# Where the miscellaneous unit of work stands in TensorE's slot of a cross-attention kernel

## The diff under test

The task now stands ahead of the transposes of the exponentials and the scores. Q projection 0 still comes behind its slot's table product, which is thereby ahead of the transposes too.

```diff
             def slot(u):
-                if u + TLEAD < ALL_UNITS:
-                    e_transposes(u + TLEAD)
-                if u + SLEAD < ALL_UNITS:
-                    scores(u + SLEAD)
                 kind, n, index = misc_task(u - 1)
                 if kind == "o":
...
                     out_project(index, 1)
                 kind, n, index = misc_task(u)
                 early = (kind, n) == ("q", 0)
                 if early and u < ALL_UNITS:
                     table_products(u)
...
                     out_project(index, 0)
+                if u + TLEAD < ALL_UNITS:
+                    e_transposes(u + TLEAD)
+                if u + SLEAD < ALL_UNITS:
+                    scores(u + SLEAD)
                 if not early and u < ALL_UNITS:
                     table_products(u)
```

## The computation

```python
q = heads(hidden_states @ W_q); k_t = heads(text_ehs @ W_k); v_t = heads(text_ehs @ W_v)
probs_t = softmax(einsum('bhsd,bhtd->bhst', q, k_t) * Dh ** -0.5)
text_out = einsum('bhst,bhtd->bhsd', probs_t, v_t)
attn_scores = einsum('bhsd,bhnd->bhsn', q, heads(ip_ehs @ W_k_ip)) * Dh ** -0.5
qsem = l2norm(einsum('bhst,bte->bhse', probs_t, text_ehs))
sem = einsum('bhse,bne->bhsn', qsem, l2norm(ip_ehs))
probs_ip = softmax(attn_scores + 0.5 * sem) * spatial_mask
out = (text_out + einsum(probs_ip, heads(ip_ehs @ W_v_ip))) @ W_out + b_out + hidden_states
```

## Where the time went without the edit

| what | before |
|---|---|
| time, median of 2 | 350.79 us |
| the profiled execution | 352.28 us, its span 350.5 us |
| TensorE busy, whole span | 320.9 us (92%) |
| VectorE / ScalarE busy, whole span | 292.9 (84%) / 291.1 us (83%) |
| TensorE, VectorE, ScalarE busy in 220 to 290 us | 68.26, 64.92, 65.04 of 70 us |
| chain of waits, whole span | TensorE 74%, ScalarE 9%, SyncE's queue 7%, VectorE 6% |
| copy of transposed exponentials (L486), copy of table product (L482), one each | 399 ns, 273 ns |
| TensorE idle before L817, released by the exponentials | 9.4 us in all |

### Profiler output for the unedited kernel

How to read it: one execution, slowest core, us unless ns; L and a number is a source line. 1 busy time by engine, 2 the same in 40 slices (tenths; PEclk the granted TensorE clock), 3 DMA queues, 4 the chain that set the end, 5 groups by cost and what they waited for, 6 DMA issues and landing times.

```text
span 350.5 us, 8992 instructions
## 1 busy us (share of the span) xinstructions
PE 320.9 (92%) x2344; PEld 301.0 (86%) x2344; DVE 292.9 (84%) x2010; ACT 291.1 (83%) x1241; POOL 139.2 (40%) x301
## 2 busy tenths in 40 slices
PE   4998988559999999999999999999999999999974
PEld 3997867458899999999999999898989899999963
DVE  5647548458999999999999999999999999999973
ACT  3736578468999999999999999999999998989951
POOL 3034400313444444444444444445444544432332
PEclk9999999959999999999999999999999999999999
DMA  6940031100010202020102010202010201000001
GB/s 200 344 136 0 4 91 27 28 5 1 22 56 21 60 19 59 20 59 21 58 22 57 21 58 21 60 19 59 19 59 21 59 19 59 22 19 22 20 22 56
DMA packets 14618, 16.99 MB, mean 48 GB/s; under 512 B 2080, under 2 KB 14024, under 8 KB 14568
## 3 DMA queue, kind: packets, MB, share of 16 engines
q1 hardware_dynamic: 14568, 16.42, 15.6%
HBM read 10.55 MB, written 5.24 MB: 45 GB/s over the span
## 4 chain that ended last, share of the span: by engine, by line
PE 74%; ACT 9%; SPq 7%; DVE 6%; DMA 2%; issue 2%
PE gv_ps L830 20%; PE mi_ps L865 11%; PE mi_ps L794 11%; PE et_ps L817 10%; PE sc_ps L809 9%; ACT e_sb L473 4%; SPq L302 3%; ACT qs L465 3%; PE mi_ps L776 2%; SPq L303 2%; DMA x_nat<-in_x 2%; PE gv_ps L907 2%; PE gv_ps L943 1%; DVE place_ctxT L616 1%; PE mi_ps L843 1%
## 5 line engine op out<-in xcount | busy, mean ns | idle before, releaser
L473 ACT ACTIVATE e_sb<-sc_ps,negmax 128x60 f32<-128x60 f32 x640 | 147.8, 323 | 14.6 <-DVE negmax L608 12.5
L830 PE MATMUL gv_ps<-tab,place_w 128*128 128x162 f32 x640 | 116.2, 304 | 7.5 <-ACT place_ctxT L482 7.5
L616 DVE CUSTOM_DVE_ANT_0 place_ctxT<-gv_ps,e_sb 128x60 f32<-128x60 f32 x640 | 100.0, 212 | 9.5 <-PE gv_ps L830 8.8
L830 PEld LDWEIGHTS gv_ps<-tab,place_w 128*128 128x128 f32 x640 | 95.7, 192 | 7.9 <-issue 7.9
L809 PE MATMUL sc_ps<-km,qs 128*128 128x256 f32 x320 | 77.9, 325 | 0.2 <-DVE qs L598 0.2
L421 POOL TENSOR_TENSOR mixed<-place_ctxT,rsum 128x320 f32<-128x320 f32 x32 | 23.8, 744 | 134.5 <-DVE rsum L723 134.5
L817 PE MATMUL et_ps<-ident,e_sb 128*128 128x128 f32 x320 | 64.6, 283 | 10.0 <-ACT e_sb L473 9.4
L486 ACT COPY place_w<-et_ps 128x256 f32<-128x256 f32 x160 | 63.8, 399 | 0.3 <-PE et_ps L817 0.3
L608 DVE TENSOR_REDUCE negmax<-sc_ps 128x4 f32<-128x240 f32 x160 | 63.6, 397 | 0.0
L817 PEld LDWEIGHTS et_ps<-ident,e_sb 128*128 128x128 f32 x320 | 38.3, 141 | 20.7 <-ACT e_sb L473 16.2
L616 DVE DVE_READ_ACCUMULATOR2_ANT quad<- 128x1 f32 x640 | 53.0, 83 | 0.0
(11 more groups left out here) (152 smaller groups left out, 534.4 us busy)
## 6 DMA issues: line engine op xcount, KB each, us to landing
x_nat<-in_x SPq DMA_DIRECT2D x16, 320.0 KB, 3.4
out<-place_w SPq DMA_DIRECT2D x32, 160.0 KB, 1.8
place_ctx<-in_ctx SPq DMA_DIRECT2D x4, 256.0 KB, 3.7
place_w<-in_L_xattn_W_v SPq DMA_DIRECT2D x1, 640.0 KB, 7.1
place_w<-in_L_xattn_W_k SPq DMA_DIRECT2D x1, 640.0 KB, 8.4
place_w<-in_L_xattn_W_k_ip SPq DMA_DIRECT2D x1, 640.0 KB, 9.9
place_w<-in_L_xattn_W_v_ip SPq DMA_DIRECT2D x1, 640.0 KB, 8.9
place_ctxT<-in_L_xattn_W_out SPq DMA_DIRECT2D x1, 640.0 KB
```

Of the source, the lines that this page charges most:

```text
L473: last = nc.scalar.activation(e_sb[:, slot, TOK * j:TOK * j + T], sc_ps[:, bank, TOK * j:TOK * j + T], ACT.Exp, bias=negmax[:, slot, j:j + 1])
L616: last = v.tensor_tensor_reduce(out=junk[:, u % 2, j, 0:T], in0=gv_ps[:, u % 2, TABW * j:TABW * j + T], in1=e_sb[:, u % ERING, TOK * j:TOK ...
L830: last = mm(gv_ps[:, u % 2, 2 * TABW * r:2 * TABW * r + 2 * TABW], eT[:, u % TRING, P * r:P * r + P], tab[:, b % 2, h:h + 2, :].rearrange( ...
```

## On the chip

New time over old: 1.0433, so slower.

The kernel takes 367.06 us (median of 11 runs, 366.18 to 369.01) against 351.92 us before (10 runs beside it). The ratio is 1.0433, 95% interval 1.0406 to 1.046: 15.1 us slower.

A forecast was written before the change was run, and what follows sets the result against it. The prediction took TensorE to set the pace (68.26 of 70 us busy); 1.15 us of new waits against 1.0 us removed gave +0.15 us a period, 2.5 us in 16 periods, so 353.5 us, between 347.5 and 359.5.

The forecast's parts named there:

- about 1.0 us of waits in a period: TensorE in the loop: 0.44 us idling, 0.2 refill behind q projection 0, 0.4 at four other transposes; all expected to go.
- q projection 1 would wait for projection 0's bank: Bank free 2.3 us after projection 0, TensorE there after 1.8: 0.5 us of waiting and 0.2 of refill a period.
- q projection 0 would wait for the x remainder: VectorE makes it some 1.4 us after the scores, TensorE arrives after 1.1: 0.3 us, 0.45 with refill.
- its way to the other side: New waits add up without small ones vanishing (1.15 against 0.65 us), or x transposes wait too: 359 us; over 2% slower, 0.19.
- 16 periods: Loop periods of ten slots, 17.9 us each, over which +0.15 us a period was summed to 2.5 us.

## Review

### Why the prediction was wrong

It forecast 353.5 us, between 347.5 and 359.5, and gave 0.19 to slower by over 2%; the kernel takes 367.06 us, 4.3% slower.

The main cause is one slot of ten. In that slot TensorE makes q projection 0 (0.95 us), whose result ScalarE and then VectorE have to read out of its bank before q projection 1, two slots on, can start. With the change the slot's table product and the projection both stand ahead of the transposes of the exponentials and the scores, which are the next input of ScalarE and VectorE. Until these come, ScalarE idles 1.03 us and VectorE 1.07 us in each period of ten slots. Both run their slots in a fixed order, with other work ahead of the reading-out, so the bank is free only 2.59 us after projection 0, and TensorE waits for it. With that slot alone put back the bank was free after 1.67 us and the kernel took 354.94 us, 12.1 of the 15.1 us less; the time from the scores one slot before projection 0's to projection 1 fell from 5.51 to 4.60 us, and the other 13.5 us of the period did not change. With that slot alone changed in the kernel before it took 360.33 us, 2.4% slower. The rest of the change without that slot costs 0.8%. The two parts alone add up to about 11 us; the other 4 come of both together. With projection 1's slot alone put back into the old order, so that TensorE has 0.46 us more to do before that projection, the kernel took 364.02 us, 3.0 us less; that projection 1 now also comes sooner for a bank that is given back late is thus the likely reason for most of these 4.

Not all of it is a hole in the other engines' work. With that slot alone changed in the kernel before, VectorE had caught up and stood idle again, as before, 7.2 us ahead of the x remainder; TensorE came to projection 0 sooner than that remainder could be there, and had the transposes and scores still to do behind it. The share of each piece stays open: no run put the table product or the transposes alone back, and none made the x remainder sooner.

Point by point:

- That TensorE sets the pace and has about 1.0 us of waits in a period, held. That these waits vanish held too: all transposes take 0.22 us afterwards. Without the waits a period is 16.9 us in both kernels (17.87 less 1.0, 19.01 less 2.08).
- That q projection 1 would wait for projection 0's bank, held, but it was put at 0.7 us a period and is 1.08 (0.83 idle, and 0.25 of refill, the time that the first operations behind a wait take longer). This is the step that failed: the bank was to be free 2.3 us after the projection, by ScalarE's copies and split (0.6 and 0.75) with VectorE's remainder right behind. VectorE wasn't ready. It had waited for the scores behind the projection, and its program has maxima, quadratic forms and, in that slot, another reduction (ipmax) ahead of the remainder, so that started after 1.72 us, not 1.4, and the bank was free after 2.59.
- That q projection 0 would wait for the x remainder, held nearly in size: 0.45 us expected, 0.57 measured (0.32 and 0.25).
- X transposes and an output projection were put at nothing in the sum, without a reason, and cost 0.43 us (0.28 and 0.15), a little more than the 0.38 us by which projection 1's wait was too small. The prediction had named the x transposes in its way to the other side, but put the whole of that at 359 us.
- So 2.08 us came where 1.15 were expected, against 1.0 that went.
- The sum counted 16 periods and the difference built up over 13. This error went the other way and was small: 0.15 us in 13 periods are 2.0 us instead of 2.4.
- The sum also took waits one by one, each by its own path. Reading that bank sooner, with TensorE's order untouched, took projection 1's wait away entirely, and the kernel still took 362.69 us: the table product ahead of it and the output projection behind it waited instead, 0.8 us in all in place of 1.08. In this kernel late work of ScalarE and VectorE costs wherever the next result is due, and not at one wait.

The Trainium skill's "Perfetto Trace Analysis", section "Optimizing Tensor Performance", wants independent groups of matmuls to rotate through banks so that reading one out overlaps the next matmuls. The trace agrees in kind: with two banks for these tasks the reading-out of 2.59 us is covered only for 1.8 us. The same page of the Trainium skill, section "Identifying Performance Opportunities", says to find what blocks the gaps of the engine that one works on and make it start sooner or end faster; that was done to the widest gap, and 4.4 of the 15.1 us came back.

### What to carry to other kernels

Where engines run interleaved slots at over 90% each, ask of a reordering first how long the others' next input is held up by all that now stands ahead of it, and what result TensorE needs of them right behind. Here one slot had both a table product and a projection ahead of the scores, and the bank of that projection was needed two slots on; two other projections of the same length could stand ahead for nothing (354.94 us with one slot put back, 354.76 with all three). Follow each result to its reader through the reader's whole program order. A wait that is taken away where it shows is only worth what the next one leaves.

### What the runs showed of the hardware

A wait of TensorE costs more than its idle time. An undisturbed projection of eight matmuls takes 0.95 us on the chain and one that follows a wait 1.20; an x transpose group 0.44 and 0.63; a pair of transposes of exponentials 0.22 and 0.44. So each interruption adds 0.2 to 0.25 us at the full granted clock (1.00 in the loop of both kernels), after 0.83 us of idling as after 0.32. It is overlap that is lost: in the kernel after, an undisturbed projection starts 0.27 us before the group ahead of it ends on the chain (221.97 against 222.24 us), and one behind a wait does not. By these figures two waits of 0.3 us are dearer than one of 0.6 by some 0.2 us, which is an estimate.
